# Loading the rgb frame at once, and a reordered start of layer 1, in a two-layer attention kernel

### What does this kernel compute?

```python
g_r  = neighborhoods(conv1x1(rgb, rgb_g_w, rgb_g_b))          # rgb: (1, 128, 96, 96) -> 64 channels
th_r = neighborhoods(conv1x1(rgb, rgb_theta_w, rgb_theta_b))
a = jnp.einsum('c,ctp->pt', wt, th_r)                         # wt = cp_w[:64], one more column per position
```

```python
g_x = maxpool2(conv1x1(x, g_w, g_b))          # values
theta_x = conv1x1(x, theta_w, theta_b)        # queries
phi_x = maxpool2(conv1x1(x, phi_w, phi_b))    # keys
attn = softmax(einsum('bqc,bck->bqk', theta_x, phi_x))
y = einsum('bqk,bkc->bqc', attn, g_x)
return batchnorm(conv1x1(y, W_w, W_b)) + x
```

### Which lines change?

In `rgb_fields` the whole image is loaded by eight DMAs that are issued ahead of everything but the constants, and stays in a buffer of its own. PSUM and output tiles get four slots, and the 16 steps are written out. In `layer1` the first chunk's queries are convolved first and the second chunk's after the first quarter. Each quarter of frame 0 has its own semaphore, and TensorE waits for it just before it convolves that quarter. The low parts of the queries and of half of the keys move in between the poolings. The first maxima are computed before the values are turned, and the low parts of the other keys and of the values come behind the maxima. The loops of SyncE over frames and stores are written out.

```diff
@@ -54,6 +54,9 @@
     STEPS = HEIGHT // ROWS
+    LOADS = 8
+    PER = STEPS // LOADS
+    RING = 4
     with ExitStack() as ctx:
@@ -61,7 +64,7 @@
-        x_sb = sb("rgb_sb", [P, 2, ROWS, WIDTH])
+        x_sb = sb("rgb_sb", [P, HEIGHT, WIDTH])
         zeros = sb("rgb_zeros", [PW, 3 * GR])
@@ -69,19 +72,19 @@
         w_g = sb("rw_g", [CH, GR])
-        g_sb = sb("rg_sb", [WIDTH, 2, ROWS, GR])
-        g_ps = ctx.enter_context(nc.psum_tensor("rg_ps", [P, 2, 512], F32))
+        g_sb = sb("rg_sb", [WIDTH, RING, ROWS, GR])
+        g_ps = ctx.enter_context(nc.psum_tensor("rg_ps", [P, RING, 512], F32))
         w_ps = ctx.enter_context(nc.psum_tensor("rw_ps", [P, 512], F32))
...
         padded = sem("r_padded")
-        loaded = [sem(f"r_loaded{u}") for u in range(2)]
+        loaded = [sem(f"r_loaded{u}") for u in range(LOADS)]
         prepared = sem("r_prepared")
...
         g_ready = sem("r_g_ready")
-        g_stored = [sem(f"r_g_stored{u}") for u in range(2)]
+        g_stored = [sem(f"r_g_stored{u}") for u in range(RING)]
@@ -95,16 +98,9 @@
-            def load(step, u):
-                sp.dma_start(x_sb[:, u, :, :], rgb[:, bass.ds(step * ROWS, ROWS), :]).then_inc(loaded[u], 16)
-
-            def store(step, u):
-                sp.wait_ge(g_ready, step + 2)
-                sp.dma_start(gr_dram[bass.ds(step * ROWS + 3, ROWS), 3:3 + WIDTH, :].rearrange("r c k -> c r k"),
-                             g_sb[:, u, :, :]).then_inc(g_stored[u], 16)
-
-            load(0, 0)
-            load(1, 1)
+            for n in range(LOADS):
+                rows = slice(n * PER * ROWS, (n + 1) * PER * ROWS)
+                sp.dma_start(x_sb[:, rows, :], rgb[:, rows, :]).then_inc(loaded[n], 16)
             sp.wait_ge(zeroed, 1)
@@ -112,15 +108,13 @@
                              ).then_inc(padded, 16)
-            with sp.Fori(0, STEPS // 2 - 1) as it:
-                for u in range(2):
-                    store(2 * it + u, u)
-                    load(2 * it + 2 + u, u)
-            for u in range(2):
-                store(STEPS - 2 + u, u)
+            for step in range(STEPS):
+                sp.wait_ge(g_ready, step + 1)
+                sp.dma_start(gr_dram[step * ROWS + 3:(step + 1) * ROWS + 3, 3:3 + WIDTH, :].rearrange("r c k -> c r k"),
+                             g_sb[:, step % RING, :, :]).then_inc(g_stored[step % RING], 16)
             sp.wait_ge(padded, 16 * 4)
-            for u in range(2):
-                sp.wait_ge(g_stored[u], 16 * (STEPS // 2 + 1))
+            for u in range(RING):
+                sp.wait_ge(g_stored[u], 16 * (STEPS // RING))
@@ -130,14 +124,15 @@
             pe.wait_ge(w_ready, 1)
-            with pe.Fori(0, STEPS // 2) as it:
-                for u in range(2):
-                    pe.wait_ge(loaded[u], (it + 1) * 16)
-                    pe.wait_ge(g_ready, it * 2 + (u + 1))
-                    for r in range(ROWS):
-                        mm = pe.matmul(g_ps[0:WIDTH, u, r * GR:(r + 1) * GR], x_sb[:, u, r, :], w_g[:, :],
-                                       start=True, stop=True)
-                    mm.then_inc(g_done, 1)
+            for step in range(STEPS):
+                if step % PER == 0:
+                    pe.wait_ge(loaded[step // PER], 16)
+                if step >= RING:
+                    pe.wait_ge(g_ready, step - RING + 1)
+                for r in range(ROWS):
+                    mm = pe.matmul(g_ps[0:WIDTH, step % RING, r * GR:(r + 1) * GR], x_sb[:, step * ROWS + r, :], w_g[:, :],
+                                   start=True, stop=True)
+                mm.then_inc(g_done, 1)
@@ -148,18 +143,16 @@
             dve.memset(zeros[:, :], 0.0).then_inc(zeroed, 1)
-            dve.sem_inc(g_ready, 1)
-            for u in range(2):
-                dve.sem_inc(g_stored[u], 16)
             dve.wait_ge(consts, 16 * 6)
             dve.wait_ge(w_ready, 1)
-            with dve.Fori(0, STEPS // 2) as it:
-                for u in range(2):
-                    dve.wait_ge(g_done, it * 2 + (u + 1))
-                    dve.wait_ge(g_stored[u], (it + 1) * 16)
-                    dve.tensor_tensor(g_sb[:, u, :, :], g_ps[0:WIDTH, u, 0:ROWS * GR].rearrange("p (r k) -> p r k", k=GR),
-                                      bias[:, :].rearrange("p (o k) -> p o k", o=1).broadcast_to([WIDTH, ROWS, GR]),
-                                      ALU.add).then_inc(g_ready, 1)
+            for step in range(STEPS):
+                at = step % RING
+                dve.wait_ge(g_done, step + 1)
+                if step >= RING:
+                    dve.wait_ge(g_stored[at], 16 * (step // RING))
+                dve.tensor_tensor(g_sb[:, at, :, :], g_ps[0:WIDTH, at, 0:ROWS * GR].rearrange("p (r k) -> p r k", k=GR),
+                                  bias[:, :].rearrange("p (o k) -> p o k", o=1).broadcast_to([WIDTH, ROWS, GR]),
+                                  ALU.add).then_inc(g_ready, 1)
@@ -958,6 +951,7 @@
         x_loaded = sem("x_loaded")
+        x_first = [sem(f"x_first{n}") for n in range(4)]
         khi_ready = sem("khi_ready")
@@ -1046,33 +1040,26 @@
-            def load(b, slot):
+            def load(b, slot, arrived):
                 for n in range(XLOADS):
-                    sp.dma_start(x_sb[:, bass.ds(slot, 1), n * PER:(n + 1) * PER],
-                                 x_dram[bass.ds(b, 1), :, n * PER:(n + 1) * PER].rearrange("a c n -> c a n")
-                                 ).then_inc(x_loaded, 16)
+                    sp.dma_start(x_sb[:, slot, n * PER:(n + 1) * PER], x_dram[b, :, n * PER:(n + 1) * PER]
+                                 ).then_inc(arrived[n], 16)
             def stores(b):
-                with sp.Fori(0, GROUPS) as it:
-                    for u in range(UNROLL):
-                        g = b * CHUNKS + it * UNROLL + u
-                        sp.wait_ge(res_ready, g + 1 + CREDIT)
-                        sp.dma_start(out_dram[bass.ds(b, 1), :, bass.ds(it * (UNROLL * QC) + u * QC, QC)]
-                                     .rearrange("a c n -> c (a n)"), res[:, u, :]).then_inc(stored[u], 16)
-
-            load(0, 0)
-            sp.wait_ge(x_loaded, 16 * XLOADS)
-            load(1, 1)
-            if frames > 2:
-                with sp.Fori(0, frames - 2) as b:
-                    stores(b)
-
-                    sp.wait_ge(res_ready, (b + 1) * CHUNKS + CREDIT)
-                    sp.wait_ge(x_loaded, (b + 2) * (16 * XLOADS))
-                    load(b + 2, b % 2)
-            sp.wait_ge(x_loaded, frames * (16 * XLOADS))
-            with sp.Fori(frames - 2, frames) as b:
+                for i in range(CHUNKS):
+                    u = i % UNROLL
+                    sp.wait_ge(res_ready, b * CHUNKS + i + 1 + CREDIT)
+                    sp.dma_start(out_dram[b, :, i * QC:(i + 1) * QC], res[:, u, :]).then_inc(stored[u], 16)
+
+            load(0, 0, x_first)
+            for n in range(XLOADS):
+                sp.wait_ge(x_first[n], 16)
+            load(1, 1, [x_loaded] * XLOADS)
+            for b in range(frames):
                 stores(b)
+                if b + 2 < frames:
+                    sp.wait_ge(x_loaded, (b + 1) * (16 * XLOADS))
+                    load(b + 2, b % 2, [x_loaded] * XLOADS)
             for u in range(UNROLL):
@@ -1199,7 +1186,7 @@
                         if i == UNROLL:
-                            pe.wait_ge(x_loaded, (b + 2) * (16 * XLOADS))
+                            pe.wait_ge(x_loaded, (b + 1) * (16 * XLOADS))
                         n = (i - UNROLL) * len(KV_SLOTS) + KV_SLOTS.index(kt)
@@ -1234,23 +1221,25 @@
             def start():
-                pe.wait_ge(x_loaded, 16 * XLOADS)
                 for n in range(NCONV):
+                    if n % (NCONV // XLOADS) == 0:
+                        pe.wait_ge(x_first[n // (NCONV // XLOADS)], 16)
+                    if n == 0:
+                        conv_q(0, 0, 0)
+                    if n == NCONV // XLOADS:
+                        pe.wait_ge(q_copied, 1)
+                        pe.wait_ge(q_low, 1)
+                        conv_q(0, 1, 1)
                     conv_kv(0, n * CONV, n, free=n >= MX)
-                conv_q(0, 0, 0)
-                pe.wait_ge(mx_reduced, NCONV)
-                pe.wait_ge(v_scaled, 2)
-                turn_v(range(KT))
-                pe.wait_ge(q_copied, 1)
-                pe.wait_ge(q_low, 1)
-                conv_q(0, 1, 1)
                 pe.wait_ge(khi_ready, 4)
-                pe.wait_ge(v_ready, 1)
                 for pair in range(PAIRS):
...
                 max_row(0)
+                pe.wait_ge(mx_reduced, START_USES)
+                pe.wait_ge(v_scaled, 2)
+                turn_v(range(KT))
@@ -1344,15 +1333,15 @@
+            take_q(0, 0)
+            take_q(1, 1)
             for n in range(4):
-                next_keys(n, 0, NCONV)
-            take_q(0, 0)
+                next_keys(n, 0, (n // 2 + 1) * (NCONV // 2))
             for n in range(2):
```

(18 more changed lines are left out.)

### What does the profiler show before the change?

One profiled execution on the slowest core, in us unless ns is written; L12 is line 12 of the kernel. 1 busy time (PEld: TensorE's weight loads), 2 busy tenths in 40 slices (PEclk: granted clock), 3 DMA queues, 4 the chain that ended last, 5 costly groups with the idle time before them and its releaser, 6 DMA issues.

```text
span 5180.5 us, 193792 instructions
## 1 busy us (share of the span) xinstructions
PE 4948.6 (96%) x81760; PEld 3327.5 (64%) x81760; DVE 4029.3 (78%) x8157; ACT 3275.3 (63%) x6635; POOL 3518.1 (68%) x3850
## 2 busy tenths in 40 slices
PE   4999999999999978999999999999999999999999
PEld 3677777777777754666666666666666666666665
DVE  2888888888888877777777777778777778777775
ACT  0677676766677654666666666666666666666666
POOL 0444444444444445888888888888888888888888
PEclk9999999999999988999999999999999999999999
DMA  6666666666666631001001001001001000100000
GB/s 129 130 137 136 134 136 131 138 132 135 135 135 135 134 85 48 14 14 50 14 14 48 14 14 50 14 14 48 14 14 42 23 14 12 51 14 14 14 14 16
DMA packets 620413, 331.92 MB, mean 64 GB/s; under 512 B 583995, under 2 KB 585449, under 8 KB 615273
## 3 DMA queue, kind: packets, MB, share of 16 engines
q1 hardware_dynamic: 619561, 319.60, 26.0%
HBM read 211.25 MB, written 108.28 MB: 62 GB/s over the span
## 4 chain that ended last, share of the span: by engine, by line
PE 53%; DVE 5%; issue 4%; POOL 0%; ACT 0%; DMA 0%; SPq 0%; DVEq 0%; POOLq 0%; ACTq 0%
PE o_ps L1159 18%; PE st_ps L1146 10%; PE st_ps L1144 10%; PE mx_ps L1117 7%; DVE part_max L1401 4%; PE mx_ps L1125 2%; PE m_ps L1105 2%; PE m_ps L1140 1%; PE m_ps L1173 1%; PE m_ps L1167 1%; PE m_ps L1174 1%; POOL probs_low L1088 0%; DVE v_f L1442 0%; DMA x_sb<-layer_out 0%; PE mx_ps L1131 0%
## 5 line engine op out<-in xcount | busy, mean ns | idle before, releaser
L1088 POOL TENSOR_TENSOR probs_low<-probs 128x512 f16<-128x512 f32 x2592 | 2655.0, 1048 | 609.0 <-ACT probs L1304 595.3
L1304 ACT ACTIVATE probs<-st_ps 128x512 f32<-128x512 f32 x2592 | 1499.2, 596 | 990.8 <-PE st_ps L1146 979.4
L1401 DVE TENSOR_REDUCE part_max<-mx_ps 128x2 f32<-128x1024 f32 (+1 forms) x1440 | 1541.7, 1114 | 278.3 <-PE mx_ps L1117 266.4
L1159 PEld LDWEIGHTS o_ps<-v_t,probs 128*128 128x128 bf16 x20736 | 1103.5, 98 | 673.4 <-issue 440.0
L1146 PE MATMUL st_ps<-q_hl,k_hi 128*128 128x512 f32 x2592 | 1497.4, 584 | 0.0
L1159 PE MATMUL o_ps<-v_t,probs 128*128 128x65 f16 (+1 forms) x20736 | 1383.2, 195 | 1.9 <-POOL probs_low L1088 1.8
L1159 PE MATMUL o_ps<-v_t,probs_low 128*128 128x65 f16 x10368 | 1048.9, 192 | 0.0
L841 POOL TENSOR_TENSOR probs_low<-probs 128x336 f16<-128x336 f32 x576 | 430.5, 747 | 906.8 <-ACT probs L673 906.8
L1144 PE MATMUL st_ps<-q_mx,k_lo 128*128 128x512 bf16 x2592 | 988.6, 381 | 4.9 <-DVE q_mx L1412 4.7
L1159 PEld LDWEIGHTS o_ps<-v_t,probs_low 128*128 128x128 f16 x10368 | 816.9, 99 | 0.0
L673 ACT ACTIVATE probs<-neg_s,lifted 128x336 f32<-128x336 f32 x576 | 331.4, 575 | 507.6 <-DVE lifted L762 496.7
(11 more groups left out here) (160 smaller groups left out, 7764.1 us busy)
## 6 DMA issues: line engine op xcount, KB each, us to landing
g_far<-layer_g SPq DMA_DIRECT2D x96, 720.0 KB, 5.5
g_near<-layer_g SPq DMA_DIRECT2D x96, 432.0 KB, 4.8
x_rows<-in_x_dram SPq DMA_DIRECT2D x96, 384.0 KB, 3.6
layer_out<-z_row SPq DMA_DIRECT2D x96, 384.0 KB, 4.5
x_sb<-layer_out SPq DMA_DIRECT2D x32, 1152.0 KB, 9.4
out_dram<-res SPq DMA_DIRECT2D x144, 256.0 KB, 2.0
layer_g<-g_parts SPq DMA_DIRECT2D x96, 288.0 KB, 3.3
gr_win<-rgb_fields_padded SPq DMA_DIRECT2D x480, 33.5 KB
```

The source lines that it names most:

```text
L1088: pool.tensor_tensor(probs_low[:, kt % RING_P, :], probs[:, kt % RING_P, :], prob_high(kt), ALU.subtract).then_inc(low_done, 1)
L1159: mm = pe.matmul(out, part[:, q * P:(q + 1) * P], some, start=(kt == 0 and q == 0 and n == 0), stop=(kt == KT - 1 and n == 2), skip_group_ ...
L1304: act.activation(probs[:, kt % RING_P, :], st_ps[:, kt % 2, :], ACT.Exp).then_inc(exp_done, 1)
L1401: dve.tensor_reduce(part_max[:, :].rearrange("p (half q s) -> p half q s", half=2, s=SUBS)[:, :, tile, sub], mx_ps[:, use % MX:use % MX + ...
```

### What were the times without the change?

| | before |
|---|---|
| time, median of 3 runs | 5189.43 us (5188.64 to 5192.19) |
| the profiled execution's own time | 5182.23 us |
| its span | 5180.5 us |
| PE busy | 4948.6 us (96%) |
| DVE busy | 4029.3 us (78%) |
| POOL busy | 3518.1 us (68%) |
| ACT busy | 3275.3 us (63%) |
| `rgb_fields`, from the start to the first instruction of `layer0` | 0 to 71.06 us |
| `layer1`, from its first DMA issue to the end | 1923.35 to 5180.5 us |

### What did the forecast say?

The prediction took TensorE's waits for loads to bound the rgb stage, and weights and value turning layer 1's start. Gains of 23.5 and 2.5 us sum to 26: 5189.4 - 26 = 5163 us, range 5156 to 5173.

### Did it help?

New time over old: 0.9963, so close to no change.

| | before | after |
|---|---|---|
| time, median of 8 runs each | 5192.22 us (5188.64 to 5198.09) | 5172.02 us (5168.80 to 5181.34) |
| ratio, with its 95% interval | | 0.9963 (0.9952 to 0.9974) |
| the profiled execution's own time, its span | 5182.23, 5180.5 us | 5170.42, 5168.6 us |
| layer 0's first instruction | 71.06 us | 49.94 us |
| layer 0, to layer 1's first DMA issue | 1852.29 us | 1864.49 us |

The change is faster by 0.37%, which is 19 us of 5192 (13 to 25 by the interval); the two medians differ by 20.2 us. The forecast was 26 us.

What follows compares the result with a forecast made beforehand.

Steps and rivals of the forecast that it cites:

- neither the load nor the eviction should stop TensorE: Rgb stage: with the image loaded ahead and four slots, TensorE runs unstopped; the stage ends at 47.5 us, 23.5 us earlier.
- 34.9 us for 16 steps: Rgb stage: 16 steps of 2.18 us of TensorE each, instead of 58.5 us up to the last eviction.
- 3.51 us behind the last eviction: End of rgb stage: layer 0's first instruction follows the last eviction's end by 3.51 us, as in the kernel before.
- The rival that the forecast named: Small-piece stores behind 4.7 MB of loads keep the rgb stage's length; layer 1 +6 us: 5195 us; chance 0.05 within 0.2%, 0.02 slower.
- waiting by quarters: Layer 1's start: convolutions start at 1945.88 us, weights are ready at 1944.79, so at most 1.1 us is gained.
- moving the turning of the values behind the maxima: Layer 1's start: 4.40 us leave the path, the turning's 2.15 us come back behind the maxima, leaving 2.25 us.
- only moved: Layer 1's start: VectorE's low parts are only moved, with no cost counted; this whole part was put at 2.5 us.
- the last one: Whole kernel: the sum of 26 us is subtracted from 5189.4 us, giving 5163 us.

### Why the parts came near the forecast of 26 us in other ways than forecast, and the first timing showed 19

**The rgb stage: near in size by luck, as two errors cancel.** The forecast was that the stage would end at 47.5 us instead of 71.06, because neither loads nor evictions would stop TensorE. In three executions with the change it ended at 47.18, 48.94 and 49.94 us, against 71.06, 73.28 and 73.86 without it: 24.0 us less in the mean, where 23.5 were forecast. This is the main cause of the measured outcome: with the rgb stage alone changed, the kernel took 5167.92 us against 5191.64 (ratio 0.996, 0.9947 to 0.9974).

**The step that failed is "neither the load nor the eviction should stop TensorE", with 34.9 us for 16 steps and 3.51 us behind the last eviction.** It left the stores out. Steps that follow each other without a break take 1.93 us and not 2.18 (30.95 us for 16), which would have ended the stage some 4 us sooner. The stores took that back. In the first profile of the change VectorE waited 20.0 us for them at 11 of 16 steps (all its waits in the stage took 34.1 us, and 30.3 where no store held it, so most of this was time to spare), TensorE was stopped for 2.3 us, the last eviction began 1.1 us after TensorE's last matmul had ended (43.50 against 42.42 us), and layer 0 began 5.88 us after it. From the forecast's terms: 47.5 + 0.4 (first matmul at 8.90) - 3.7 (16 steps of 1.95 us) + 2.3 + 1.1 + 2.4 = 50.0 us, and 49.94 were measured. With an output tile for each step the evictions ended at 40.30 us and the stage still at 50.09, so it was not the number of slots. With the same bytes stored in pieces of 1560 instead of 260 bytes (to places where layer 0 does not read them, so for the time alone) a store landed in 2.0 us instead of 6.5, the stores moved at 296 GB/s for 1.25 us in which they had a backlog, instead of 92, and the stage ended at 42.84 us. The pieces of 260 bytes are therefore what sets the end of the changed stage. The rival that the forecast named, stores in small pieces behind 4.7 MB of loads, was real, but it cost 4 to 7 us (47.18 to 49.94 against 42.84) and not 23.

That short pieces cost DMA rate is also a rule of the Trainium skill, in "DMA: Bandwidth & Descriptors", Specifications, which asks for at least 512 bytes and gives a read-modify-write below that as the reason. The trace agrees as to the rate: from 30 to 40 us stores of 260-byte pieces kept the DMA engines at a share of 0.82 for 92 GB/s, those of 1560-byte pieces at 0.28 for 84 GB/s, and the latter reached 296 GB/s where several came at once. No run here shows whether read-modify-write is the reason.

**The start of layer 1: 2.5 us were forecast, 2.9 measured in the mean, by another way.** The way to the first exponential was forecast as 1.1 us at most from waiting by quarters (the weights are ready only then) and 4.40 - 2.15 = 2.25 us from moving the turning of the values behind the maxima, with VectorE's low parts (the remainders of values that are split in two) "only moved", at no price. The weights do set the start now, about 1 us earlier. The step that failed is that the low parts cost nothing. In the kernel before, those of the keys, queries and values stood in front of the maxima: from the end of VectorE's poolings to its first reduction of the maxima it took 15.34 us there, and 4.65 with the change. Of these 10.7 us, 3.6 are lost ahead of them, since the poolings end later: some low parts now stand between them, and TensorE has a new stop of 2.65 us. So in the profiled pair the last reduction of the first chunk's maxima came 7.07 us sooner, and 2.40 us came back behind it. It was not only the turning that came back, but a chain: the values are turned (2.18 us), cast by ScalarE, and only then does ScalarE load its table for the exponential (1.28 us). With layer 1 alone changed the kernel took 5183.93 us against 5191.64 (ratio 0.9987, 0.9978 to 0.9996).

How much of this an execution shows goes with TensorE's granted clock. In four of five profiles with the changed start it fell from 2.4 to 1.2 GHz behind the new stop, and the next 20 matmuls took 8.41 us; in the profiled execution of the first timing it did not, and they took 6.72. The first exponential came 68.32 to 69.01 us behind layer 1's first issue in the four and 67.21 us in the one. In the three profiles with the old start the 48 matmuls of the convolutions took 17.12, 18.14 and 18.69 us, as the clock rose to 2.4 GHz sooner or later, and the first exponential came at 70.12, 71.31 and 71.88 us.

**The sum, and the first timing.** The parts give 24.0 + 2.9 = 26.9 us. The first timing of the whole change gave 5172.02 against 5192.22 us (ratio 0.9963, 0.9952 to 0.9974), 19 us; a second timing gave 5160.58 against 5190.62 us (ratio 0.9947, 0.9934 to 0.9961), 27.5 us. Their mean is 23 us. So no part of the gain is seen to be given back as a rule, though 2 or 3 us would not show. What the forecast treated as fixed is not: layer 0 took between 1852.29 and 1864.49 us in six executions in which its code was the same, and it took 1852.29 and 1862.38 us in two executions of one and the same program, the kernel before. In the profiled execution of the first timing it was at the slow end, 1864.49 us; in that of the second, 1857.74. Of the 9.8 us between the spans of these two executions of the changed kernel (5168.6 and 5158.8 us), layer 0 has 6.8 and the rgb stage 2.8. Against the second profile of the kernel before (5192.84 us, near the medians of that kernel) the profiled execution of the first timing is 22.5 us shorter: the rgb stage gives 23.9 and the start of layer 1 4.1 us, and layer 0 takes back 2.1 and the part behind the first exponential 3.4. The step of the forecast that failed here is the last one: it subtracted 26 us from a median of three runs as if the stages that it does not touch, nine tenths of the time and more, took the same time in each execution. The range, 5156 to 5173 us, reaches both medians, the first only just.

**What stays open.** Why layer 0 differs from execution to execution was not traced. Its drift is spread over its 96 rows and shows in no single wait. TensorE's granted clock can be a part of it at most: by the clock in stretches of 2 us, TensorE stood at 1.2 GHz for an estimated 46.6 us of the shortest layer 0 (1852.29 us) and 62.9 us of the longest (1864.49), but for 51.1 us of one that took 1862.38. The two timings of the changed kernel do not overlap (lowest 5168.80 in the first, highest 5163.53 in the second), so something was the same through each and differed between them; no run tells what. It did not act on the kernel before alike, which gave 5192.22 and 5190.62 us beside them.

### What carries over to other kernels?

When a stage's loads are taken off its path, look at once at the stores: price a transfer by its pieces and not only its bytes, and compare the time from issue to landing before and after, since it tells a backlog (6.5 us against 3.2). Where a gain of 0.5% is sought in a kernel of 5 ms, compare stage by stage over several profiles: stages that the change does not touch differed here by 12 us between two profiles, half of the gain. A new stop of an engine is to be priced with what its clock does behind it: the 2.65 us here cost 1.7 us more in four of five profiles. And where work is moved behind something on the path, follow it to the end of its chain, the table load included, before counting what it leaves.

### What did the runs show of the hardware?

Fields stored in 260-byte pieces moved at 92 GB/s with a DMA share of 0.82, in 1560-byte pieces at 84 GB/s with 0.28 (at TensorE's pace), and at 296 GB/s for 1.25 us in which they had a backlog. In the changed kernel's layer 1 TensorE's granted clock fell to its lower level, 1.2 GHz, for a short time near the end of a frame, after a stretch in which TensorE was busy 8.27 of 10 us. The busy time by stretches around one such place:

```profile
2360.00:2370.00 10.00, 10.00 (x139) 6.45 (x140) 8.25 (x12) 7.49 (x14) 8.51 (x9) 1.00 0.02 6
2370.00:2380.00 10.00, 8.27 (x111) 5.43 (x109) 7.46 (x14) 6.74 (x15) 7.79 (x8) 1.00 0.06 24
2381.00:2384.00 3.00, 3.00 (x25) 1.70 (x24) 1.86 (x2) 1.09 (x2) 1.93 (x2) 0.50 0.00 0
```

It did so near the ends of seven frames in this execution and of four in the first of the kernel before, which may be part of the 1.7 us that the changed kernel lost between the first exponential and the end in that pair. No run changes the clock alone, but the profiles point to it: by the granted clock in stretches of 2 us, TensorE stood at 1.2 GHz for an estimated 19.4 us of the shortest such part (3183.55 us, the second profile of the kernel before) and for 33.2 us of the longest (3186.96 us, the changed kernel's first).
